# A graph layer on one core: x kept in SBUF through the k/v stage, and the aggregation one step ahead of the dense layers

## Chip, core and metric

The kernel runs on one of the eight cores of one Trainium2 chip. The metric is the device time of one execution in microseconds (us); less is better. TensorE is called PE, VectorE DVE, ScalarE ACT, GpSimd POOL; SP is SyncE, which computes nothing here and only issues DMAs.

## What is computed

```
xn  = layernorm(x)                                # x: 6250 x 256, f32
agg = segment_sum(xn[src], dst)                   # 106250 edges, sorted by dst, self loops included
gin = relu(((1+eps) xn + agg) W1 + b1) W2 + b2
q, k, v = elu(xn Wq + bq)+1, elu(xn Wk + bk)+1, xn Wv + bv      # 8 heads of 32
mix = (q (k^T v) / (q sum(k) + 1e-6)) Wo + bo     # k^T v runs over all nodes
x1  = x + gin + mix
t   = layernorm(x1)
p   = softmax(t Wr^T); the 2 largest, scaled to sum 1 -> combine (6250 x 8)
out = x1 + t + sum_e combine_e * (gelu(t We1_e + be1) We2_e + be2)      # 8 experts
```

## The kernel before

Nodes are cut into 49 tiles of 128 rows (the last has 106); two tiles make a superstep, of which there are 25. There are three stages.

**Table stage.** SP loads x in batches of eight tiles into two buffers (`load_x`). DVE takes the statistics of a batch (L1234, L1237) and works out scale and bias of each row in some fifteen small instructions that wait for one another (`scales`, L1239 to L1246). ACT normalizes each tile (L715) and writes the f16 upper half of its table row, scaled by 2048 (L711); DVE writes the lower half, the rest (L1253). For each batch SP stores the normalized rows (`xn_scratch`, L513) and the table rows (`table_scratch`, L519), and loads the next pair of weight matrices (L495). Every weight is held as two parts: ACT copies the upper one out of the staging buffer (L682) and POOL subtracts it to give the lower one (L613). Between batches, DVE finds where each tile's edges begin (`control_chunks`, L1177 to L1187, then, with rows that POOL fetches by an indirect DMA at L618, `control_edges`, L1194 to L1217).

**Mix stage (k and v).** For each tile ACT loads its normalized rows back from DRAM (L676), PE transposes them (L903), projects them to k and v (L915) and adds k^T v into PSUM two tiles later (L925); ACT and DVE do the splits, the biases, Exp and the features (L731, L742, L744, L1325, L1332, L1340). A table of numbers, `BESIDE`, puts other work behind certain tiles: `w n i` splits piece i of weight pair n (ACT L688, DVE L1312) and loads the next pair, `hot s u` makes the one-hot matrices of tile u of superstep s (L1280), `agg s u` sums that tile's edges on PE (L878). So tiles 0 to 3 are aggregated here, behind tiles 9, 19, 27 and 37.

**Main loop.** `main_program` walks through `ORDER` once per step, on every engine. A name belongs to one of four stages, and `AHEAD` says which superstep the stage works on in step n: "a" (load x, one-hots, edge sums, h) n+2, "p" (load xn) n+1, "g" (q, the two layers of the graph part, norm, router) n, "m" (the experts) n-1. There are 26 steps, 0 to 25.

Beside all this, POOL fetches the table rows of the edges: 18 indirect DMAs per tile (L624) of 128 rows each, into a ring that holds two tiles. The gathers of tile t+2 wait until PE has summed tile t. They begin when the whole table lies in DRAM (`table_complete`).

## Time and profile before

| | us |
|---|---|
| median of 3 runs | 1390.94 |
| lowest and highest run | 1387.83, 1394.35 |
| the profiled execution | 1388.58 |
| its span in the profile | 1386.7 |

| engine | busy, us | share of the span |
|---|---|---|
| PE | 1195.1 | 86% |
| DVE | 979.0 | 71% |
| POOL | 887.4 | 64% |
| ACT | 704.6 | 51% |

A share is a mean over stages that differ: the table stage has next to no PE, the end of the span no POOL. "Busy" on POOL counts an indirect DMA's descriptor work and not the time in which its next one is issued, so that an engine at 64% may still have no room. The mean granted clock is 0.963 of full speed.

### The profile page before, as it was taken

What the parts mean: (1) busy time and instruction counts of PE and PEld (TensorE: products, weight loads), DVE (VectorE), ACT (ScalarE), POOL (GpSimd) and SP (SyncE); (2) the same over time, 40 slices, a digit from 0 to 9 for tenths busy, and PEclk for the clock granted to TensorE, in tenths of its full rate; (3) what the DMA queues carried; (4) which work ended last, traced back from release to release, by engine and by line L of the source; (5) the groups of instructions that cost most, each with busy time, mean ns of one, the idle gap of its engine ahead of it and who ended that gap; (6) DMA issues with size and microseconds to landing.
All of it is one profiled execution on the core that took longest, in us unless ns stands there. A gap on an engine that the chain in (4) does not pass through costs nothing.

```text
span 1386.7 us, 27664 instructions
## 1 busy us (share of the span) xinstructions
PE 1195.1 (86%) x8447; PEld 1034.8 (75%) x8447; DVE 979.0 (71%) x3393; ACT 704.6 (51%) x1413; POOL 887.4 (64%) x916
## 2 busy tenths in 40 slices
PE   0037997879999998999899889989999899899997
PEld 0025776669877987887788778878888788788887
DVE  7967655665777676776777677768767777687664
ACT  4654443345535553555456545644555355546554
POOL 1237775377777777777777777777777777772000
PEclk9999999898999998999899999999999999999999
DMA  9875553234444443444344434444444444441000
GB/s 282 283 242 171 157 149 114 76 109 132 128 119 123 133 125 112 131 133 122 111 134 133 119 114 136 130 121 126 127 127 131 113 132 132 118 125 53 20 12 12
DMA packets 116955, 175.67 MB, mean 127 GB/s; under 512 B 32219, under 2 KB 88371, under 8 KB 116914
## 3 DMA queue, kind: packets, MB, share of 16 engines
q0 software_dynamic: 42400, 115.71, 28.9%
q10 hardware_dynamic: 35964, 33.61, 8.1%
q1 hardware_dynamic: 38550, 25.85, 6.2%
q8 instruction: 20, 0.33, 0.1%
q14 instruction: 21, 0.17, 0.0%
HBM read 155.89 MB, written 19.20 MB: 126 GB/s over the span
## 4 chain that ended last, share of the span: by engine, by line
PE 73%; DVE 11%; DMA 5%; ACT 4%; issue 4%; POOL 2%; SPq 0%; ACTq 0%; DVEq 0%; POOLq 0%
PE bank L961 23%; PE bank L948 22%; PE bank L878 14%; PE bank L915 3%; PE bank L974 3%; DMA area<-xn_scratch 2%; PE bank L1071 2%; POOL ring L624 2%; DMA ring<-table_scratch,idx_stage 2%; DVE onehot L1280 2%; PE bank L1007 2%; PE bank L1039 1%; DVE area L1392 1%; DVE ring L1253 1%; ACT wkv L777 1%
## 5 line engine op out<-in xcount | busy, mean ns | idle before, releaser
L624 POOL DMA_INDIRECT ring<-table_scratch,idx_stage x882 | 865.2, 981 | 304.4 <-issue 267.6
L961 PE MATMUL bank<-we,wkv 128*128 128x256 f32 (+1 forms) x2352 | 341.4, 296 | 7.3 <-DVE wkv L1351 4.6
L961 PEld LDWEIGHTS bank<-we,wkv 128*128 128x128 f32 (+1 forms) x2352 | 307.9, 195 | 22.0 <-ACT wkv L777 9.4
L948 PE MATMUL bank<-tokT,we 128*128 128x256 f32 (+1 forms) x2400 | 320.8, 285 | 0.0
L948 PEld LDWEIGHTS bank<-tokT,we 128*128 128x128 f32 x2400 | 299.7, 192 | 0.0
L878 PE MATMUL bank<-ring,onehot 128*128 128x512 f16 x882 | 229.3, 401 | 59.0 <-DMA ring<-table_scratch,idx_stage 25.5
L1351 DVE TENSOR_TENSOR wkv<-area,wkv 128x512 fp32r<-128x512 f32 (+1 forms) x200 | 135.5, 678 | 149.0 <-ACT wkv L777 148.3
L771 ACT ACTIVATE area<-bank,be 128x256 f32<-128x256 f32 (+1 forms) x400 | 164.8, 463 | 70.7 <-PE bank L948 70.2
L878 PEld LDWEIGHTS bank<-ring,onehot 128*128 128x128 f16 x882 | 78.3, 101 | 146.9 <-DVE onehot L1280 37.8
L1392 DVE SCALAR_TENSOR_TENSOR area<-bank,comb,area 128x256 f32<-128x256 f32 (+1 forms) x392 | 169.0, 471 | 17.3 <-PE bank L961 16.9
L1280 DVE TENSOR_SCALAR onehot<-iota_h,dst_rel 128x128 f16<-128x128 f16 x882 | 159.1, 277 | 3.6
L777 ACT ACTIVATE wkv<-area 128x512 fp32r<-128x512 f32 (+1 forms) x200 | 124.4, 622 | 21.8 <-PE bank L961 16.3
L835 ACT ACTIVATE area<-area,gnm,gy 128x256 f32<-128x256 f32 (+1 forms) x49 | 26.9, 595 | 198.0 <-DVE gnm L1458 198.0
L915 PE MATMUL bank<-wkv,xT 128*128 128x512 f32 (+1 forms) x294 | 83.0, 419 | 0.0
L903 PE MATMUL bank<-ident,area 128*128 128x128 f32 (+1 forms) x98 | 20.5, 292 | 70.5 <-DMA area<-xn_scratch 69.9
L845 ACT ACTIVATE etop<-top,ntop 128x8 f32<-128x8 f32 (+1 forms) x49 | 14.3, 293 | 115.8 <-DVE ntop L1475 115.8
L903 PEld LDWEIGHTS bank<-ident,area 128*128 128x128 f32 (+1 forms) x98 | 11.3, 143 | 76.1 <-POOL we L613 59.6
L974 PE MATMUL bank<-ident,area 128*128 128x128 f32 (+1 forms) x392 | 58.3, 282 | 6.5 <-ACT area L835 3.4
L771 ACT ACT_TABLE_LOAD x49 | 62.9, 1283 | 0.9
L793 ACT ACTIVATE xT<-bank 128x512 fp32r<-128x512 f32 (+1 forms) x25 | 14.7, 589 | 93.5 <-PE bank L974 93.5
L915 PEld LDWEIGHTS bank<-wkv,xT 128*128 128x128 f32 (+1 forms) x294 | 53.0, 194 | 9.9 <-issue 0.4
L1071 PEld LDWEIGHTS bank<-wr,tokT 128*128 128x128 f32 (+1 forms) x294 | 47.6, 241 | 9.3 <-issue 5.0
(153 smaller groups left out, 1530.7 us busy)
## 6 DMA issues: line engine op xcount, KB each, us to landing
ring<-table_scratch,idx_stage POOLq DMA_INDIRECT x882
area<-xn_scratch ACTq DMA_DIRECT2D x48, 256.0 KB
area<-in_x SPq DMA_DIRECT2D x12, 512.0 KB, 7.4
table_scratch<-ring SPq DMA_DIRECT2D x6, 1024.0 KB, 6.8
area<-xn_scratch ACTq DMA_DIRECT2D x48, 128.0 KB
area<-in_x ACTq DMA_DIRECT2D x24, 256.0 KB
out<-area ACTq DMA_DIRECT2D x24, 256.0 KB
xn_scratch<-area SPq DMA_DIRECT2D x3, 1024.0 KB
```

The costliest lines, as they stand in the source:

```text
L624: pool.indirect_dma_start(out=ring[:, u, j, :].bitcast(F32), out_offset=None, in_=table_d.bitcast(F32), in_offset=bass.IndirectOffsetOnAxi ...
L771: last = act.activation(tokens(gact[:, i % 2], s)[:, half], tokens(halves(ps_l1[i % 2]), s)[:, half], ACT.Gelu, bias=be1[:, i, half:half + 1])
L777: act.activation(tokens(gT[:, i % 2, 0], s), tokens(gact[:, i % 2], s), ACT.Copy).then_inc(c_ghi.sem, 1)
L878: return pe.matmul(ps_agg[:, :], onehot[:, u, j, :], ring[:, u, j, :], start=j == 0, stop=j == J - 1)
L915: last = pe.matmul(ps_kvp[u][0:r, :], mxT[:, u, ap, k, 0:r], wkv[:, wp, k, :], start=n == 0, stop=n == len(PASSES) * KH - 1)
L948: last = pe.matmul(tokens(halves(bank_), s)[:, half], weight[:, wp, k, half * P:(half + 1) * P], tokens(act_parts[:, ap], s)[:, k], start= ...
L961: last = pe.matmul(halves(bank_)[0:r, t, :], act_parts[:, ap, k, t * P:t * P + r], weight[:, wp, k, :], start=n == 0, stop=n == len(pairs) ...
L974: last = pe.transpose(halves(bank_)[:, k, t * P:t * P + r], src[0:r, t, k * P:(k + 1) * P], ident[0:r, 0:r])
L1071: last = pe.matmul(ps_g[1][0:r, t * NE:(t + 1) * NE], tokT[:, v, ap, k, t * P:t * P + r], wr[:, wp, k, :], start=n == 0, stop=n == len(PAS ...
L1280: last = dve.tensor_scalar(onehot[:, u, j, :], iota_h[:, :], dst_rel[:, u, j:j + 1], None, ALU.is_equal)
L1351: return dve.tensor_tensor(tokens(parts_[:, 1], s), tokens(whole, s), tokens(parts_[:, 0], s).bitcast(F32), ALU.subtract)
L1392: last = dve.scalar_tensor_tensor(out=acc[0:r, v, t, :], in0=halves(ps_l2[i % 2])[0:r, t, :], scalar=comb[0:r, v, t, i:i + 1], in1=acc[0:r ...
```

## The change

The normalized x of all 49 tiles stays in SBUF, in a tensor `lx` that lies in the space of the expert weights `we`. All loads of x are issued at the start, and the scales are worked out for four groups of tiles instead of seven batches. POOL computes the table's lower half. The mix stage transposes out of `lx`; its rows go to DRAM after the table is complete, on SP's queue, since the main loop still reads them there. As `we` is occupied until then, the expert weights are split beside the mix stage, pair n after the tiles that lie in its place have been transposed and stored. The bias of v leaves the tiles and is added once, by way of k's sum, to k^T v. Stage "a" works on superstep n+1 in step n; step 0 has no edge sums left to do, and those of the last superstep come one step later.

The diff, cut to its core:

```diff
+LN_GROUPS = [(0, 8), (8, 16), (16, 32), (32, TILES)]
+LN_MOST = max(b - a for a, b in LN_GROUPS)

+        with nc.sbuf_tensor("lx", [P, TILES, D], F32) as lx:
+            pass
+        we = sb("we", [P, NE * 4 * KH * D], F32R)
...
         STAGE = {key: stage for stage, keys in STAGE.items() for key in keys}
-        AHEAD = {"a": 2, "p": 1, "g": 0, "m": -1}
+        AHEAD = {"a": 1, "p": 1, "g": 0, "m": -1}
         LOOP_FROM = 2
+        BESIDE_STEPS = 2
...
                     s = n + ahead
-                    if not (isinstance(n, int) and not 0 <= s < STEPS):
-                        stage_fn(key, s, [int(n) for n in arg], (u + ahead) % 2)
+                    if isinstance(n, int) and not (BESIDE_STEPS if STAGE[key] == "a" else 0) <= s < STEPS:
+                        continue
...
-        EARLY_W = 7
-        BESIDE = {j: [f"w {EARLY_W + j // 2} {j % 2}"] for j in range(2 * (len(weights) - EARLY_W))}
-        BESIDE[3] += ["loadxa 0", "hot 0 0"]
-        BESIDE[5] += ["hot 0 1"]
-        BESIDE.update({9: ["agg 0 0", "hot 1 0"], 19: ["agg 0 1", "loadxa 1", "hot 1 1"], 27: ["agg 1 0"], 37: ["agg 1 1"]})
+        EARLY_W = 3
+        BESIDE = {1: ["w 3 0"], 3: ["w 3 1"]}
+        for n in range(EARLY_W + 1, len(weights)):
+            freed = LB * (n - EARLY_W)
+            for i in range(2):
+                BESIDE.setdefault(min(freed + 2 * i, TILES - 1), []).append(f"w {n} {i}")
+        for j, names in {6: ["loadxa 0", "hot 0 0"], 13: ["agg 0 0"], 14: ["hot 0 1"], 23: ["agg 0 1", "loadxa 1"],
+                         24: ["hot 1 0"], 33: ["agg 1 0"], 34: ["hot 1 1"], 43: ["agg 1 1"]}.items():
+            BESIDE[j] = BESIDE.get(j, []) + names
...
-            load_x(1, 1)
+            for half in range(2):
+                cut_ = slice(half * LB // 2, (half + 1) * LB // 2)
+                sp.dma_start(lx[:, cut_, :], ln_batch(x_d, 0)[:, cut_]).then_inc(s_lx[half], 16)
+            sp.dma_start(ln_x(1), ln_batch(x_d, 1)).then_inc(s_lx[2], 16)

             sp.dma_start(d_cur, dst_d[0:P * CHUNKS].rearrange("(p c) -> p c", p=P)).then_inc(s_dst, 16)
             sp.dma_start(d_next, dst_d[1:P * CHUNKS + 1].rearrange("(p c) -> p c", p=P)).then_inc(s_dst, 16)
...
+
+            sp.wait_ge(s_lzero, 1)
+            sp.dma_start(ln_x(LBATCHES), ln_batch(x_d, LBATCHES)).then_inc(s_lx[LBATCHES + 1], 16)
+            load_w(0)
             for b in range(LBATCHES + 1):
                 last = b == LBATCHES
-                load_x(b + 2, 0)
-                sp.wait_ge(s_lxn, ln_tiles(b))
-                sp.dma_start(batch(xn_d, b), lxn[b % 2][0:LAST_ROWS, 0, :] if last else lxn[b % 2]
-                             ).then_inc(s_lout[b % 2], 16)
-                load_x(b + 2, 1)
                 sp.wait_ge(s_llo, ln_tiles(b))
-                sp.dma_start(batch(table_d, b), rows16).then_inc(s_lout[b % 2], 16)
-                load_w(b + 2)
...
+                sp.dma_start(ln_batch(table_d, b), rows16).then_inc(s_lout[b % 2], 16)
+                if b == 1:
+                    load_w(1)
+                elif b == 2:
+                    load_w(2)
...
             with sp.If(extra < 1):
                 table_complete()
+            sp.wait_ge(s_lxn, TILES)
+            for b in range(LBATCHES + 1):
+                sp.dma_start(ln_batch(xn_d, b), ln_x(b)).then_inc(s_xst[b], 16)
+                if b == 1:
+                    load_w(EARLY_W)
+            load_w(EARLY_W + 1)
+            sp.dma_start(wo[:, :, :], w["wo"].rearrange("(k p) n -> p k n", p=P)).then_inc(s_wo, 16)
             pair_program(sp, indices, 2)
...
+            def weight_lo(n):
+
                 pool.wait_ge(s_whi, PIECES[n + 1])
                 for (lo, whole), (hi, _) in zip(parts(n, 1), parts(n, 0)):
                     pool.tensor_tensor(out=lo, in0=whole, in1=hi.bitcast(F32), op=ALU.subtract).then_inc(s_wlo, 1)
-                if n == 1:
+
+            def table_lo(tile):
+
+                t, b = tile % LB, tile // LB
+                pool.wait_ge(s_lhi, tile + 1)
+                pool.tensor_tensor(out=ltab[:, b % 2, t, 1, :], in0=lx[:, tile, :], in1=ltab[:, b % 2, t, 0, :],
+                                   op=ALU.subtract).then_inc(s_llo, 1)
+
+            for tile in range(TILES):
+                table_lo(tile)
+                if tile == 2 * LB - 1:

                     pool.wait_ge(s_ctlchain, CTL_CHUNKS)
                     for n in range(2):
...
                             bounds_check=CHUNKS, oob_is_err=False).then_inc(s_row[n], 16)
+                elif tile == 3 * LB - 1:
+                    weight_lo(0)
+                elif tile == 5 * LB - 1:
+                    weight_lo(1)
...
             def weight_beside(n, i):

                 act.wait_ge(s_wload[n % 2], 16 * loaded_pieces(n))
+                if n > EARLY_W and i == 0:
+
+                    b = n - EARLY_W - 1
+                    act.wait_ge(s_mt, ln_tiles(b))
+                    act.wait_ge(s_xst[b], 16)
                 act.activation(hi, whole, ACT.Copy).then_inc(s_whi, 1)
...
+            def table_hi(tile):
+                t, b = tile % LB, tile // LB
+                if t == 0 and b >= 2:
+
+                    act.wait_ge(s_lout[b % 2], 16 * (b // 2))
+                act.wait_ge(s_lxn, tile + 1)
+                act.activation(ltab[:, b % 2, t, 0, :], lx[:, tile, :], ACT.Copy).then_inc(s_lhi, 1)
+
+            for n, (first, stop) in enumerate(LN_GROUPS):
+                act.wait_ge(s_lrs, n + 1)
+                for tile in range(first, stop):
+                    act.activation(lx[:, tile, :], lx[:, tile, :], ACT.Identity,
+                                   bias=lnm[:, tile:tile + 1], scale=lrs[:, tile:tile + 1]).then_inc(s_lxn, 1)
+                    if tile > first:
+                        table_hi(tile - 1)
+                    if tile == 3 * LB - 2:
+                        weight_hi(0)
+                    elif tile == 5 * LB - 2:
+                        weight_hi(1)
+                table_hi(stop - 1)
+            weight_hi(2)
             act.wait_ge(s_bias, 160)
             act.activation(wr[:, 0], wr_f[:, :, :], ACT.Copy).then_inc(s_wrs, 1)
...
+                act.wait_ge(s_kb, j + 1)
                 wait_tile(act, s_kf, j - 1)
                 act.activation(kr[0:r, u, :], kb[0:r, u, :], ACT.Relu, scale=-1.0).then_inc(s_kr, 1)
                 act.wait_ge(s_kr, j + 1)
                 act.activation(kr[0:r, u, :], kr[0:r, u, :], ACT.Exp, scale=-1.0).then_inc(s_ke, 1)

+                wait_tile(act, s_kva, j - 1)
+                act.activation(vf[0:r, u, :, 0:P], halves(ps_kvp[u])[0:r, 1, :].rearrange("p (k c) -> p k c", k=KH),
+                               ACT.Copy).then_inc(s_vf, 1)
                 elif key == "gelu":
                     c_l1.wait(act, s, i + 1)
-
-                    c_glo.wait(act, s, i - 1)
                     for half in range(KH):
-                        last = act.activation(tokens(gact[:, i % 2], s)[:, half], tokens(halves(ps_l1[i % 2]), s)[:, half],
+                        last = act.activation(tokens(halves(ps_l1[i % 2]), s)[:, half], tokens(halves(ps_l1[i % 2]), s)[:, half],
                                               ACT.Gelu, bias=be1[:, i, half:half + 1])
                     last.then_inc(c_g.sem, 1)
                     c_g.wait(act, s, i + 1)

                     c_l2.wait(act, s, i - 1)
-                    act.activation(tokens(gT[:, i % 2, 0], s), tokens(gact[:, i % 2], s), ACT.Copy).then_inc(c_ghi.sem, 1)
+                    act.activation(tokens(gT[:, i % 2, 0], s), tokens(halves(ps_l1[i % 2]), s), ACT.Copy).then_inc(c_ghi.sem, 1)
...
-                if isinstance(j, int):
-                    pe.wait_ge(s_mxn[u], 16 * (j // 2 + 1))
-                else:
-                    pe.wait_ge(s_mxn[u], j * 8 + (16 - 8 * u))
-
                 wait_tile(pe, s_mlo, j - 1)
                 for k in range(KH):
-                    last = pe.transpose(halves(ps_mt[u])[:, k, 0:r], mxn[0:r, u, k * P:(k + 1) * P], ident[0:r, 0:r])
+                    last = pe.transpose(halves(ps_mt[u])[:, k, 0:r], lx[0:r, j, k * P:(k + 1) * P], ident[0:r, 0:r])
                 last.then_inc(s_mt, 1)
...
                         c_khi.wait(pe, s, 1)
                         c_klo.wait(pe, s, 1)

-                    c_g.wait(pe, s, i - 1)
+                    c_ghi.wait(pe, s, i - 1)
+                    c_glo.wait(pe, s, i - 1)
                     product_T(ps_l1[i % 2], we1[:, :, i], tokT[:, v], s).then_inc(c_l1.sem, 1)
             pe.wait_ge(s_wlo, PIECES[1])
             pe.wait_ge(s_kv1, 2)
+            pe.wait_ge(s_lxn, TILES)
             transposes_mix(0, 0)
...
+            def tile_stats(tile):
+
+                if tile % LB == 0 or tile == LB // 2:
+                    dve.wait_ge(s_lx[tile // LB + (tile > 0)], 16)
+                dve.bn_stats(lstat[:, tile, :], lx[:, tile, :]).then_inc(s_lstat, 1)
+
...
-            for b in range(LBATCHES + 1):
-                lo_tiles += [(b, t) for t in range(batch_size(b)[1])]
-                if b < LBATCHES:
-                    scales(b + 1)
-                while lo_tiles:
-                    table_lo(*lo_tiles.pop(0))
-                if b in between:
-                    between[b]()
+            between = {0: [control_chunks], 1: [control_edges], 3: [control_most, small_values]}
+            for tile in range(*LN_GROUPS[0]):
+                tile_stats(tile)
+            for n, (first, stop) in enumerate(LN_GROUPS):
+                if n + 1 < len(LN_GROUPS):
+                    stats_left += range(*LN_GROUPS[n + 1])
+                scales(first, stop)
+                while stats_left:
+                    tile_stats(stats_left.pop(0))
+                for step in between.get(n, []):
+                    step()
             for k in range(KH):
-                dve.tensor_tensor(kvm[:, k, :], ps_kva[k][:, 0:P], headmask[:, :], ALU.mult)
                 last = dve.tensor_copy(ksum[:, k:k + 1], ps_kva[k][:, P:P + 1])
             last.then_inc(s_kvx, 1)
             dve.wait_ge(s_kvx, 1)
+            for k in range(KH):
+                last = dve.scalar_tensor_tensor(out=kvm[:, k, :], in0=bkv[:, 1, k * P:(k + 1) * P], scalar=ksum[:, k:k + 1],
+                                                in1=ps_kva[k][:, 0:P], op0=ALU.mult, op1=ALU.add)
+            last.then_inc(s_kvx, 1)
+            dve.wait_ge(s_kvx, 2)
+            for k in range(KH):
+                last = dve.tensor_tensor(kvm[:, k, :], kvm[:, k, :], headmask[:, :], ALU.mult)
+            last.then_inc(s_kvx, 1)
             for k in range(KH):
```

How this moves instructions, at three places. On PE, the end of the mix stage and the main loop's step 0, before (L1104 is the output product, L974 a transpose, L948 and L961 dense products, L1039 the normalizer, L878 an edge sum, L1071 the router):

```order
L1039 MATMUL bank<-ksm,area 128x4 x4
L974 MATMUL bank<-ident,area 128x128 x4
L878 MATMUL bank<-ring,onehot 128x512 x6
L961 MATMUL bank<-wg,rTs 128x256 x6
L961 MATMUL bank<-kvwo,qTs 128x256 x6
L961 MATMUL bank<-wg,rTs 128x256 x6
L961 MATMUL bank<-kvwo,qTs 128x256 x6
L878 MATMUL bank<-ring,onehot 128x512 x12
L974 MATMUL bank<-ident,area 128x128 x4
L878 MATMUL bank<-ring,onehot 128x512 x6
L1071 MATMUL bank<-wr,tokT 128x8 x12
L878 MATMUL bank<-ring,onehot 128x512 x12
```

and after (the same operations as L976, L1042, L950, L963, L1075):

```order
L1042 MATMUL bank<-ksm,area 128x4 x4
L976 MATMUL bank<-ident,area 128x128 x4
L963 MATMUL bank<-wg,rTs 128x256 x6
L963 MATMUL bank<-kvwo,qTs 128x256 x6
L963 MATMUL bank<-wg,rTs 128x256 x6
L963 MATMUL bank<-kvwo,qTs 128x256 x6
L976 MATMUL bank<-ident,area 128x128 x4
L1075 MATMUL bank<-wr,tokT 128x8 x12
L976 MATMUL bank<-ident,area 128x128 x8
```

The edge sums of step 0 are gone; those of tiles 4 and 5 come in step 1.

On SP's queue, the last two batches of the table stage and what follows, before:

```order
L513 DMA xn_scratch<-onehot 128x8x256
L519 DMA table_scratch<-ring 128x8x512
L495 DMA stage_w<-in_we 128x2x256 x2
L513 DMA xn_scratch<-area 106x256
L519 DMA table_scratch<-ring 106x512
L495 DMA stage_w<-in_we 128x2x256 x2
```

and after, from the index loads of the first tiles on (the stores of xn are L567, weight loads L480):

```order
L557 DMA idx_stage<-in_src 128x18
L558 DMA dst_stage<-in_dst 128x18
L563 COMPARE_AND_BRANCH
L563 UNCONDITIONAL_BRANCH
L567 DMA xn_scratch<-lx 128x8x256 x2
L480 DMA stage_w<-in_we 128x2x256 x2
L567 DMA xn_scratch<-lx 128x8x256 x4
L567 DMA xn_scratch<-lx 106x256
L480 DMA stage_w<-in_we 128x2x256 x2
L571 DMA wo<-in_wo 128x2x256
```

Loads of weights stood behind the store of one batch each; now the first pair of expert weights stands behind two of the seven xn stores and the second behind all seven.

On POOL, between its constants and the first gather, before (L613 splits weights, L618 fetches rows of dst):

```order
L613 TENSOR_TENSOR wkv<-stage_w,wkv 128x2x256 x2
L613 TENSOR_TENSOR wq<-stage_w,wq 128x512
L613 TENSOR_TENSOR wg<-stage_w,wg 128x512
L618 DMA ring<-in_dst,row_i 49x128 x2
L613 TENSOR_TENSOR wg<-stage_w,wg 128x512
L613 TENSOR_TENSOR we<-stage_w,we 128x512 x8
```

and after (L614 is the table's lower half, L608 a weight split, L623 the fetch):

```order
L614 TENSOR_TENSOR ring<-lx,ring 128x256 x16
L623 DMA ring<-in_dst,row_i 49x128 x2
L614 TENSOR_TENSOR ring<-lx,ring 128x256 x8
L608 TENSOR_TENSOR wkv<-stage_w,wkv 128x2x256 x2
L614 TENSOR_TENSOR ring<-lx,ring 128x256 x16
L608 TENSOR_TENSOR wq<-stage_w,wq 128x512
L608 TENSOR_TENSOR wg<-stage_w,wg 128x512
L614 TENSOR_TENSOR ring<-lx,ring 128x256 x9
L608 TENSOR_TENSOR wg<-stage_w,wg 128x512
```

POOL took no part in the table and now makes its lower half in all 49 tiles, with the fetch of dst behind the sixteenth; the eight splits of expert weights left it.

## Rows read from the trace of the kernel before

**Rows 1.** Windows by stage: from:to, us, then PE, PEld, DVE, ACT, POOL, PEclk, DMA, GB/s.

```profile
0.00:87.10 87.10, 0.30 (x2) 0.24 (x2) 69.12 (x272) 48.08 (x113) 21.06 (x34) 1.00 0.90 288
87.10:239.10 152.00, 129.82 (x666) 98.44 (x666) 94.60 (x296) 63.55 (x156) 104.67 (x109) 0.99 0.52 153
239.10:260.60 21.50, 17.77 (x86) 13.44 (x86) 12.00 (x46) 5.39 (x10) 0.00 (x0) 0.70 0.12 34
260.60:1257.90 997.30, 934.14 (x6798) 816.17 (x6799) 725.77 (x2540) 519.68 (x991) 761.63 (x774) 0.96 0.44 125
1257.90:1386.70 128.80, 113.03 (x897) 106.46 (x896) 77.53 (x241) 67.92 (x144) 0.00 (x0) 0.98 0.05 16
```

**Rows 2.** Groups on POOL, 260.6 to 1257.9: busy us, mean ns, idle before.

```profile
L624 POOL DMA_INDIRECT ring<-table_scratch,idx_stage x774 | 761.6, 984 | 264.1 <-issue 227.3 <-PE bank L878 36.8
```

**Rows 3.** Timeline of POOL: start, duration, what; idle before it and its releaser.

```profile
95.97 0.98 POOL L624 DMA_INDIRECT ring<-table_scratch,idx_stage  x1 [7.75 <-issue]
...
260.68 0.94 POOL L624 DMA_INDIRECT ring<-table_scratch,idx_stage  x1 [28.56 <-PE bank L878]
...
1256.87 0.95 POOL L624 DMA_INDIRECT ring<-table_scratch,idx_stage  x1 [0.30 <-issue]
```

**Rows 4.** Timeline of PE in steps 0 and 1, and where steps 23 and 24 begin.

```profile
265.71 1.58 PE L1071 MATMUL bank<-wr,tokT 128*128 128x8 f32 x12
...
269.76 1.04 PE L974 MATMUL bank<-ident,area 128*128 128x128 f32 x8
...
295.44 1.47 PE L878 MATMUL bank<-ring,onehot 128*128 128x512 f16 x6
...
1288.05 1.04 PE L974 MATMUL bank<-ident,area 128*128 128x128 f32 x8
...
1328.15 0.53 PE L974 MATMUL bank<-ident,area 106*128 106x106 f32 x4
```

**Rows 5.** Timeline of DVE in the table stage.

```profile
14.96 1.41 DVE L1234 BATCH_NORM_STATS2 lstat<-area 128x6 f32<-128x256 f32 x4 [1.19 <-DMA area<-in_x]
...
25.03 0.16 DVE L1246 SCALAR_TENSOR_TENSOR lnm<-lmv,ly 128x8 f32<-128x8 f32 x1
...
30.67 0.16 DVE L1187 CAST row_i<-cs 49x2 int32<-49x2 f32 x1
...
49.32 0.27 DVE L1194 TENSOR_SCALAR ring<-ring,cs 49x128 f32<-49x128 int32 x1
...
51.77 0.15 DVE L1217 TENSOR_SCALAR ctl_i<-cs 49x1 int32<-49x1 f32 x1
...
69.45 1.12 DVE L1127 SCALAR_TENSOR_TENSOR lt<-lt,lv 128x8 f32<-128x8 f32 x1
```

**Rows 6.** Timeline of ACT in the table stage, around one batch.

```profile
61.69 1.09 ACT L715 ACTIVATE area<-area,lnm,lrs 128x256 f32<-128x256 f32 x2 [4.72 <-DVE lnm L1246]
...
68.08 1.13 ACT L682 ACTIVATE we<-stage_w 128x512 fp32r<-128x512 f32 x2
```

**Rows 7.** Timeline of POOL in the table stage: two weight splits.

```profile
69.29 2.48 POOL L613 TENSOR_TENSOR we<-stage_w,we 128x512 fp32r<-128x512 f32 x2 [8.73 <-ACT we L682]
```

**Rows 8.** Timeline of SP: the last table store is issued.

```profile
85.09 0.25 SPq L519 DMA_DIRECT2D table_scratch<-ring  x1
```

**Rows 9.** Timeline of PE in the mix stage: L925 of two neighbouring tiles, and the last.

```profile
137.61 0.61 PE L925 MATMUL bank<-area 128*128 128x129 f32 x4
...
139.67 0.61 PE L925 MATMUL bank<-area 128*128 128x129 f32 x4
...
233.66 0.71 PE L925 MATMUL bank<-area 106*128 106x129 f32 x4 [0.31 <-DVE area L1340]
```

**Rows 10.** DMA issues of weights: KB each, median us from issue to landing.

```profile
stage_w<-in_we SPq DMA_DIRECT2D x12, 256.0 KB, 5.3
stage_w<-in_we ACTq DMA_DIRECT2D x4, 256.0 KB, 3.6
```

**Rows 11.** Windows: 5 us of the mix stage with gathers and reads of xn.

```profile
100.00:105.00 5.00, 3.35 (x18) 2.42 (x17) 4.51 (x18) 2.10 (x5) 3.78 (x5) 1.00 0.95 303
```

More of the change, by code:

```diff
@@ L377, in gps_layer @@
         weights = [([w["wk"], w["wv"]], "kv"), ([w["wq"], w["wg1"]], "q1"), ([w["wg2"]], "g2")]
-        weights += [([w["we1"][e], w["we2"][e]], e) for e in range(NE)]
+        weights += [([w["we1"][e], w["we2"][e]], e) for e in (NE - 1, *range(NE - 1))]
         PIECES = [0]
@@ L407, in hook @@
                             stage_fn("h", n, [int(arg[1])], n % 2)
-            end = (TILES - 1 - MIX_AHEAD) // 2 * 2
-            j = 0
-            while j < TILES:
-                stop = min([t + 1 for t in BESIDE if t >= j] + [end])
-                if MIX_LOOP <= j < end and stop - j >= 4:
-                    with eng.Fori(j // 2, stop // 2) as turn:
-                        tile_fn(turn * 2, 0)
-                        tile_fn(turn * 2 + 1, 1)
-                    j = stop
-                else:
-                    tile_fn(j, j % 2)
-                    j += 1
-                hook(j - 1)
+            for j in range(TILES):
+                tile_fn(j, j % 2)
+                hook(j)
         def pair_program(eng, tile_fn, start=0):
@@ L608, in _ @@
             pool.wait_ge(s_const, 9 + P // HD)
-            for n in range(EARLY_W):
+            def weight_lo(n):
                 pool.wait_ge(s_whi, PIECES[n + 1])
@@ L810, in stage @@
                     c_w1.wait(act, s, 1)
-                    c_rlo.wait(act, s, 0)
                     for half in range(KH):
-                        last = act.activation(tokens(rT, s)[:, half], tokens(halves(ps_g[0]), s)[:, half], ACT.Relu,
+                        last = act.activation(tokens(halves(ps_g[0]), s)[:, half], tokens(halves(ps_g[0]), s)[:, half], ACT.Relu,
                                               bias=bg1[:, half:half + 1])
@@ L818, in stage @@
                     c_o.wait(act, s, 0)
[L819 removed]
+                    act.activation(tokens(rTs[:, 0], s), tokens(halves(ps_g[0]), s), ACT.Copy).then_inc(c_rhi.sem, 1)
                 elif key == "spread":
@@ L828, in stage @@
                     c_qs.wait(act, s, 1)
-                    act.activation(tokens(qTs[:, 0], s), tokens(qs, s), ACT.Copy).then_inc(c_qhi.sem, 1)
+                    c_o.wait(act, s, 0)
+                    act.activation(tokens(qTs[:, 0], s), tokens(halves(ps_g[1]), s), ACT.Copy).then_inc(c_qhi.sem, 1)
                 elif key == "tok":
```

201 lines of the change are left out of this document (70 added, 131 removed).

## Prediction

> **What bounds the kernel now.** I read the span by stages first [rows 1]: a table stage with no PE to speak of (87.1), the mix stage (152.0), a short start of the main loop (21.5), then 997.3 in which PE is busy for 934 and POOL for 762, and an end of 128.8 in which POOL does nothing. By these shares PE looks like the bound of the long stage. The group of the gathers says otherwise [rows 2]: 774 of them, 984 ns each, and 264.1 of idle time before them. Of that, 28.56 belongs to the first one [rows 3], which waited for an edge sum; the other 235.5 are "issue", 0.30 for each gather. 774 x (0.984 + 0.304) = 997, the whole stretch: POOL never waits for anything that the profile shows. A tile costs it 18 x 1.288 = 23.2, a step 46.4, while PE is busy 934 of 997, so 43.5 of the 46.4, and fills the rest with waits. So the main loop runs at the pace of the gathers, and the span is the sum of three: the moment at which the gathers start again (260.7), 997.2, and the end behind the last of them (128.8): 1386.7. The profiled execution took 1388.58, 1.9 more than its span, and lies 2.4 under the median, 1390.94.
>
> Before 260.68 POOL had gathered six tiles and stood still, as tile 6 needs the ring space of tile 4, whose sum PE made in step 0, 21.6 after the main loop's start at 239.1 [rows 1, 3].
>
> **The change, part by part.** The long stretch is the same 774 gathers at the same price. What changes is what lies ahead of it and behind it.
>
> *The end.* The sum of tile 48 is in step 22 now and in step 23 after the change; behind it stand one step fewer. Step 23 lasts from 1288.05 to 1328.15 [rows 4], so 40.1 go: 128.8 - 40.1 = 88.7.
>
> *The restart.* With one step ahead, tile 4 is summed in step 1. Step 0 lasted 30.7 (239.1 to 269.76) and had 36 matmuls of edge sums in it, which go. Its router ends at 267.29, 28.2 after the start; if all sums before the router lay in waits, it stays 28.2, if none did, 24 of them at 1.47 per six take 5.9 off: 22.3. PE was busy 17.8 of the first 21.5 there, so they partly filled waits; I take 26.5. In step 1 the first tile's sum ends at 296.91, 27.2 after the step's beginning. So the gathers start again 53.7 after the main loop's start and not 21.6: 32.1 later. POOL, which nothing else holds, idles for it.
>
> *The table stage.* ACT, with 0.80 per tile ((68.08 - 61.69) / 8, both halves, [rows 6]), becomes its pace: 49 x 0.80 = 39.2, and four weight copies of 0.57 are 2.3. Its start: the second batch's statistics now stand between the steps of the first group's scales, and these rows landed at 14.96 [rows 5]; 2.5 later is 17.5. Two gaps: `control_chunks` (25.19 to 30.83, 5.6) lies between the first and second group's scales, and ACT's eight tiles, 6.4, cover about what the chain itself takes (at most 8.8, 16.37 to 25.19, with the lower halves between its steps, [rows 5]), so I count 6 as open. Then `control_edges` (49.32 to 51.92, 2.6) must wait for POOL's two fetches, which now stand behind the table's lower halves of 16 tiles; on DVE it stands ahead of the third group's scales. Two fetches at 0.98, a landing under 3.6 (the weights' in [rows 10]), 2.6, and the chain for 16 tiles, about 7 by the 8.8 above, leave ACT idle for 15, an estimate. Together 17.5 + 39.2 + 2.3 + 6 + 15 = 80, where PE's mix stage starts (it waits for all of xn) against 87.1.
>
> The lower half on POOL is not in the trace. The nearest is the weight split of twice the width, 1.24 [rows 7]; half of that is 0.62, under ACT's 0.80, and hidden. Bounds: 0.27, as a 128-wide DVE instruction [rows 5], and 1.24. A DVE instruction of 128x8 beside such a split took 1.12 [rows 5], where another of its form took 0.16: the two engines do hold each other up. The Trainium skill (GPSIMD Engine Reference, "Key points") says that POOL shares its SBUF interfaces with DVE and collides with DVE instructions that have two inputs in SBUF, and that elementwise work is about twice as fast on DVE. The trace agrees on the collision; by the rule the move is wrong, and it would make the second rival below likelier.
>
> *The mix stage.* Now 152.0: 49 tiles at 2.06 (139.67 - 137.61, [rows 9]) are 101; four edge sums of three groups of 1.47 are 17.6; from the last accumulation (234.37) to the loop 4.7; the other 28.7 are the start and waits, with DMA engines 95% busy and PE 3.35 of 5.0 in a stretch like the one at 100 [rows 11]. The reads of xn and the eight splits in the first tiles go; one-hot bursts and the cold start stay. I take 15 of the 28.7; bounds 0 and 28.7.
>
> New waits: ACT must split the first expert pair after tile 1. Its load stands on SP's queue behind the table's end and two stores of xn, 1 MB each. The table's end follows its last store, as now, by at most 10.9 (85.09 to 95.97, [rows 3, 8]), so at about 89; 2.5 MB at 303 GB/s at best [rows 11] land at 98. ACT stands at this wait from 84 with the features of the next tiles behind it, and PE runs out of work two tiles later, at 88: 10 lost. The second pair (after tile 8) stands behind all stores: 7.4 MB from 89 on, at 303 GB/s 24, at 178 (303 less the loop's 125) 42; I take 36, so 125, where PE would run dry at about 117: 8 lost, bounds 0 and 13. The last two pairs are split after tile 48, with a load between them: 3.6 [rows 10], two copies of 0.57, two subtractions of 1.24, some 7.9, and the bias in k^T v some 0.6. The mix stage is then 101 + 17.6 + 15 + 18 + 4.7 + 8.5 = 164.8, and the main loop starts at 244.8, 5.7 later.
>
> Whether loads wait for stores ahead of them is a question of the queue. The trace has loads on SP's queue, among stores, at 5.3 and on ACT's at 3.6 [rows 10], so a store ahead costs something, but the two are not far apart. The Trainium skill (DMA: Bandwidth & Descriptors, "Queues, rings and completion order") says that each engine has one ring per queue and consumes its descriptors in ring order, so that a load waits until everything ahead of it on SP's queue has been taken up: by it the 18 are due; without it they fall, which is the first rival.
>
> The other edits (gelu, router and relu in place, v's bias) exchange waits of a microsecond in a stage that POOL paces, with 2.9 per step between PE's 43.5 and POOL's 46.4 as their cover; without it, 26 x 1 = 26.
>
> **Sum.** 244.8 + 53.7 + 997.2 + 88.7 = 1384.4, with 1.9 outside the span 1386.3, against 1388.58: 2.3 less, which is nothing. On the median 1388.6, so 1389. The forecast is no change that can be measured; a measurement of this kernel can tell about 0.5%, 7 us, so 1384 to 1398. The likeliest case by itself spans 1380 to 1400, by the bounds of the mix stage's start.
>
> **Rivals.** *The loads come through.* If weight loads land in 3.6 to 5.3 as now though stores stand ahead, PE loses nothing in the mix stage: 1389 - 18 = 1371. For it: nothing in the trace waits for such a load that long. Against it: 7.4 MB must pass somewhere, and the stretch at 100 shows DMA full with less.
>
> *POOL becomes the table's pace.* If a lower half takes 1.24, POOL falls behind ACT by 0.44 per tile, 33 tiles in the last two groups: 14.5; ACT waits for it, as a table buffer is free only when its store has landed, and table, first gather and the loads behind it come later. With the collisions on DVE's scales 16 in all: 1389 + 16 = 1405, slower. It decides from 0.80 per tile on. For it: 1.12 against 0.16 beside POOL's work. Against it: DVE does far less in that stage once the lower half is off it (69 busy of 87 now).
>
> *The end does not get shorter.* If step 24 stretches by what step 23 gives up, with the sum of tile 48, h and the norm in one row behind the last gather, the restart's 32 and the 5.7 stay unpaid: 1389 + 40 = 1429. Against it: in the end as it is, with all sums done early, PE is busy 113 of 128.8 [rows 1], so the dense work sets its length and not a wait behind a sum.
>
> **Chances.** Forecast 0.42, of which 0.29 within 0.5%, 0.08 faster and 0.05 slower; loads come through 0.27 (0.25 faster, 0.02 within); POOL as pace 0.21 (0.20 slower, 0.01 within); no shorter end 0.10 (slower). Together faster 0.33, same 0.32, slower 0.35. The range, 1368 to 1410, takes in the first two rivals and leaves out the third and the tails of the others.
>
> **What would show it.** Right: gathers start at about 88, pause from some 227 to 298, then run without a wait to some 1296, and 89 follow; PE idle near the fourth and eleventh tile of the mix stage, released by ACT, which waits for a weight load; POOL's lower half under 0.80. Wrong: a gap between gathers inside the loop (PE or DMA paces it, and the restart costs less than 32), a mix stage under 150, a table stage over 90, or an end over 100.

## The result, and the profile after

The change makes the kernel faster: 1382.22 us against 1395.05, medians of 19 runs each; the ratio is 0.9913, with a 95% interval of 0.9898 to 0.9929. The forecast was no change, at 1389, in a range of 1368 to 1410.

The profiled execution of after has a span of 1382.7, 4.0 less than before's 1386.7. The medians are 12.8 apart, in part because before's profiled execution, 1388.58, is among its quickest (1387.83 to 1403.03) and after's, 1384.86, is not. The traces are therefore used for where the time lies, and the ratios for how much it is.

First the windows by stage (from:to, us, then PE, PEld, DVE, ACT, POOL, PEclk, DMA, GB/s), to be laid beside [rows 1]: table stage, mix stage, main loop up to the gathers' restart, the gathers, the end.

```profile
0.00:82.58 82.58, 0.30 (x3) 0.28 (x3) 37.01 (x176) 42.29 (x102) 39.22 (x71) 1.00 0.55 177
82.58:252.02 169.44, 133.52 (x667) 105.16 (x667) 86.36 (x258) 81.29 (x217) 108.65 (x114) 0.89 0.52 161
252.02:311.30 59.28, 47.58 (x293) 42.49 (x294) 32.16 (x112) 23.61 (x46) 0.00 (x0) 0.77 0.08 23
311.30:1289.30 978.00, 926.98 (x6841) 812.05 (x6840) 726.47 (x2546) 511.34 (x994) 740.39 (x774) 0.98 0.45 128
1289.30:1382.70 93.40, 82.16 (x649) 77.20 (x649) 53.76 (x168) 46.35 (x105) 0.00 (x0) 0.98 0.05 15
```

The gathers' stretch is 978.0 and was 997.2 (the window of 997.3 in [rows 1] begins a little before the first of them), with the same 774 gathers. Ahead of it everything is longer, behind it 35.4 are gone. Here are the group of the gathers in that stretch, and the first of them on POOL's timeline, which answer to [rows 2, 3]:

```profile
L635 POOL DMA_INDIRECT ring<-table_scratch,idx_stage x774 | 740.4, 957 | 298.5 <-issue 234.3 <-PE bank L884 64.2
```

```profile
311.31 0.94 POOL L635 DMA_INDIRECT ring<-table_scratch,idx_stage  x1 [60.91 <-PE bank L884]
```

One gather takes 957 ns in place of 984; the 0.30 between two of them is as it was. 774 x 0.027 = 21; two waits for an edge sum, of 1.3 and 1.35, take 2 of it back. They start again at 311.31 (before: 260.68). So from trace to trace: 50.6 later, 19.2 shorter, 35.4 less behind, -4.0 in all.

Why a gather is cheaper shows where one was dear. In the trace of before 83 of the 774 took over 1 us and cost 28.9 beyond 0.945 each; after, 37 and 7.7. One of the 83, on POOL's timeline of before, and what DVE did at that moment:

```profile
403.25 1.58 POOL L624 DMA_INDIRECT ring<-table_scratch,idx_stage  x1 [0.30 <-issue]
```

```profile
403.33 0.68 DVE L1351 TENSOR_TENSOR wkv<-area,wkv 128x512 fp32r<-128x512 f32 x1
```

The gather is 0.63 longer than its 0.95. The DVE instruction (0.68) is the lower half of gelu, which reads two tensors in SBUF; it began 0.08 after the gather. Falling into a gather is not enough to hold it up, though. A lower half that begins later in one costs nothing, as here, 0.62 after the start:

```profile
273.71 0.95 POOL L624 DMA_INDIRECT ring<-table_scratch,idx_stage  x1 [0.30 <-issue]
```

```profile
274.33 0.69 DVE L1351 TENSOR_TENSOR wkv<-area,wkv 128x512 fp32r<-128x512 f32 x1 [0.86 <-ACT wkv L777]
```

Laid against each other over the whole stretch, the two timelines show what counts: whether the DVE instruction is running some 0.12 us after the gather's start. Of the 83 dear gathers 82 have at that moment a DVE instruction of 128x512 with two SBUF inputs, 73 of them the lower half of gelu; 66 of the 82 instructions had begun before the gather, none later than 0.08 after its start. Each of these gathers is longer by what was left of the instruction at that moment, to within some 0.01. The 118 lower halves of gelu that began between 0.12 and 0.94 after the start of a gather not held up otherwise left it at 0.96 or less, and took 0.69 themselves, as they do when no gather runs. Near the start itself it isn't sharp: of the instructions begun from 0.05 before it to 0.08 after it, five cost nothing.

After the change the same line reads one tensor from PSUM (`wkv<-bank,wkv`), as gelu is done in place there. Here is one that runs across the start of a gather:

```profile
401.18 0.95 POOL L635 DMA_INDIRECT ring<-table_scratch,idx_stage  x1 [0.30 <-issue]
```

```profile
400.83 0.69 DVE L1339 TENSOR_TENSOR wkv<-bank,wkv 128x512 fp32r<-128x512 f32 x1 [0.42 <-ACT wkv L783]
```

In the trace of after, over 150 gathers have such an instruction of 128x512 with one input in PSUM, and none with two in SBUF, running at that moment, and the longest of them took 0.96. What is left of dear gathers there lies beside two other instructions with two SBUF inputs, the output bias added to x (5.2) and the sum of x1 and t (2.4).

In the stages ahead, ACT's timeline shows the two waits for weight loads, and PE's what they cost it:

```profile
103.24 0.63 ACT L698 ACTIVATE we<-stage_w 128x512 fp32r<-128x512 f32 x1 [9.92 <-DMA stage_w<-in_we]
...
125.33 0.63 ACT L698 ACTIVATE we<-stage_w 128x512 fp32r<-128x512 f32 x1 [4.59 <-DMA stage_w<-in_we]
```

```profile
105.64 1.23 PE L927 MATMUL bank<-area 128*128 128x129 f32 x4 [10.09 <-DVE area L1328]
...
127.73 1.23 PE L927 MATMUL bank<-area 128*128 128x129 f32 x4 [4.35 <-DVE area L1328]
...
244.33 1.23 PE L927 MATMUL bank<-area 106*128 106x129 f32 x4 [6.37 <-DVE area L1328]
```

Each of these groups of four follows a pause and takes 1.23, where it takes 0.61 in the midst of the stage ([rows 9]). The granted clock behind the first pause is 0.50 (the number before the last two), the lower of PE's two levels, 1.2 GHz:

```profile
105.64:108.50 2.86, 2.86 (x10) 2.57 (x11) 1.74 (x4) 2.24 (x7) 2.25 (x3) 0.50 1.07 389
```

Over the whole stage it is 0.89 and was 0.99. The third wait is the last pair of expert weights at the stage's end. DMA issues of the stretch 80 to 140 (KB each, median us to landing), beside [rows 10]:

```profile
xn_scratch<-lx SPq DMA_DIRECT2D x6, 1024.0 KB, 12.7
...
stage_w<-in_we SPq DMA_DIRECT2D x4, 256.0 KB, 8.8
```

### The profile page after: what moved, and what is told of

It reads as the page before. It is cut to its first block, busy times and chain, and to the rows that moved or that the text cites. A ratio compares the mean times of both kernels' runs of the same rounds, so it can differ in the third digit from the quotient of the medians.

```text
span 1382.7 us, 27184 instructions
## 1 busy us (share of the span) xinstructions
PE 1190.5 (86%) x8447; PEld 1037.2 (75%) x8447; DVE 935.8 (68%) x3259; ACT 704.9 (51%) x1462; POOL 888.3 (64%) x958
## 4 chain that ended last, share of the span: by engine, by line
POOL 37%; PE 32%; issue 17%; DVE 5%; DMA 4%; ACT 4%; SPq 2%; POOLq 0%; ACTq 0%; DVEq 0%
POOL ring L635 36%; PE bank L963 9%; PE bank L950 9%; PE bank L884 5%; PE bank L917 3%; PE bank L927 1%; PE bank L1075 1%; SPq L567 1%; ACT lx L716 1%; DMA stage_w<-in_we 1%; PE bank L976 1%; DMA lx<-in_x 1%; DMA ring<-table_scratch,idx_stage 1%; DVE lstat L1234 1%; DVE onehot L1271 1%
## 5 line engine op out<-in xcount | busy, mean ns | idle before, releaser
L635 POOL DMA_INDIRECT ring<-table_scratch,idx_stage x882 | 845.0, 958 | 357.6 <-issue 272.5
L963 PE MATMUL bank<-we,wkv 128*128 128x256 f32 (+1 forms) x2352 | 337.9, 294 | 9.1 <-DVE wkv L1339 6.1
L963 PEld LDWEIGHTS bank<-we,wkv 128*128 128x128 f32 (+1 forms) x2352 | 304.3, 193 | 27.0 <-issue 11.6
L950 PE MATMUL bank<-tokT,we 128*128 128x256 f32 (+1 forms) x2400 | 319.8, 284 | 0.0
L950 PEld LDWEIGHTS bank<-tokT,we 128*128 128x128 f32 x2400 | 298.9, 191 | 0.0
L884 PE MATMUL bank<-ring,onehot 128*128 128x512 f16 x882 | 219.5, 387 | 30.3 <-DVE onehot L1271 13.9
L1339 DVE TENSOR_TENSOR wkv<-bank,wkv 128x512 fp32r<-128x512 f32 (+1 forms) x200 | 135.1, 676 | 134.9 <-ACT wkv L783 134.9
L777 ACT ACTIVATE bank<-bank,be 128x256 f32<-128x256 f32 (+1 forms) x400 | 160.0, 439 | 76.2 <-PE bank L950 75.7
L783 ACT ACTIVATE wkv<-bank 128x512 fp32r<-128x512 f32 (+1 forms) x200 | 117.6, 588 | 24.1 <-PE bank L963 17.0
L904 PE MATMUL bank<-ident,lx 128*128 128x128 f32 (+1 forms) x98 | 20.3, 297 | 59.9 <-ACT lx L716 59.9
L976 PE MATMUL bank<-ident,area 128*128 128x128 f32 (+1 forms) x392 | 59.3, 285 | 9.0 <-ACT area L841 5.4
L917 PEld LDWEIGHTS bank<-wkv,xT 128*128 128x128 f32 (+1 forms) x294 | 56.3, 206 | 12.8 <-issue 2.5
L927 PE MATMUL bank<-area 128*128 128x129 f32 (+1 forms) x196 | 34.0, 300 | 30.1 <-DVE area L1328 30.1
L904 PEld LDWEIGHTS bank<-ident,lx 128*128 128x128 f32 (+1 forms) x98 | 13.8, 156 | 61.3 <-issue 60.3
L851 ACT ACTIVATE etop<-top,ntop 128x8 f32<-128x8 f32 (+1 forms) x49 | 14.3, 293 | 89.1 <-DVE ntop L1463 89.1
L927 PEld LDWEIGHTS bank<-area 128*128 128x128 f32 (+1 forms) x196 | 31.7, 209 | 37.2 <-DVE area L1328 33.5
## 6 DMA issues: line engine op xcount, KB each, us to landing
xn_scratch<-lx SPq DMA_DIRECT2D x6, 1024.0 KB, 12.7
```

The costliest lines, as they stand in the source:

```text
L635: pool.indirect_dma_start(out=ring[:, u, j, :].bitcast(F32), out_offset=None, in_=table_d.bitcast(F32), in_offset=bass.IndirectOffsetOnAxi ...
L777: last = act.activation(tokens(halves(ps_l1[i % 2]), s)[:, half], tokens(halves(ps_l1[i % 2]), s)[:, half], ACT.Gelu, bias=be1[:, i, half: ...
L783: act.activation(tokens(gT[:, i % 2, 0], s), tokens(halves(ps_l1[i % 2]), s), ACT.Copy).then_inc(c_ghi.sem, 1)
L884: return pe.matmul(ps_agg[:, :], onehot[:, u, j, :], ring[:, u, j, :], start=j == 0, stop=j == J - 1)
L917: last = pe.matmul(ps_kvp[u][0:r, :], mxT[:, u, ap, k, 0:r], wkv[:, wp, k, :], start=n == 0, stop=n == len(PASSES) * KH - 1)
L927: last = pe.matmul(ps_kva[k][:, 0:P + 1], kf[0:r, u, k * P:(k + 1) * P], vf[0:r, u, k, 0:P + 1], start=isinstance(j, int) and j == 0, stop ...
```

## The experiments

Two theories stood for the cheaper gathers. A: DVE instructions that read two SBUF tensors hold a gather up, and the edits in place took most of them out of the main loop. B: the aggregation's new place in the steps moved one-hots and sums against the gathers. Each ratio is to the kernel before, with its 95% interval. The last three columns are from one profiled execution each.

| kernel | ratio | gathers restart | their stretch | behind it |
|---|---|---|---|---|
| before | 1 | 260.7 | 997.2 | 128.8 |
| after | 0.9913 (0.9898 to 0.9929) | 311.3 | 978.0 | 93.4 |
| e1_gelu_sbuf | 0.9982 (0.9963 to 1.0) | 311.9 | 985.6 | 93.5 |
| e2_before_gelu_psum | 0.9834 (0.9817 to 0.9851) | 261.2 | 976.9 | 130.2 |
| e3_two_ahead | 0.9914 (0.9894 to 0.9935) | 273.4 | 975.2 | 129.8 |
| e4_loads_first | 0.9813 (0.9795 to 0.9832) | 293.4 | 976.2 | 98.9 |
| e5_before_all_psum | 0.9815 (0.9783 to 0.9848) | 259.9 | 971.4 | 130.5 |
| e6_control_later | 0.9842 (0.9809 to 0.9875) | 299.3 | 976.6 | 89.1 |
| e7_together | 0.9729 (0.9686 to 0.9772) | 283.7 | 976.3 | 89.3 |
| e8_together_two_ahead | 0.9701 (0.9669 to 0.9733) | 243.2 | 974.2 | 129.3 |
| e9_bias_in_psum | 0.9708 (0.9673 to 0.9743) | 282.3 | 975.3 | 90.5 |

**e1: after, with gelu's output in SBUF again.** The diffs of this section are cut to their core; waits that go with an edit are left out.

```diff
...
-                        last = act.activation(tokens(halves(ps_l1[i % 2]), s)[:, half], tokens(halves(ps_l1[i % 2]), s)[:, half],
+                        last = act.activation(tokens(gact[:, i % 2], s)[:, half], tokens(halves(ps_l1[i % 2]), s)[:, half],
...
-                    lo_part(gT[:, i % 2], halves(ps_l1[i % 2]), s).then_inc(c_glo.sem, 1)
+                    lo_part(gT[:, i % 2], gact[:, i % 2], s).then_inc(c_glo.sem, 1)
...
```

> The changed kernel, but gelu writes SBUF again, so that DVE's lower half of it reads two SBUF tensors (200 instructions of 128x512) as before the change. Theory A (a gather is held up by DVE instructions with two SBUF inputs, and moving gelu to PSUM took most of these away): the gathers' mean goes from 0.946 us in the main loop back to about 0.98, their stretch from 978 to about 995, and the time rises by 12 to 19 us, to about 1.003 of the kernel before. Rival B (the cheaper gathers come from the aggregation's new place in the steps, which moves one-hots and sums against them): gathers stay at 0.946 to 0.958 and the time stays at about 0.991 of the kernel before.

Seven in a thousand slower than after, some 10 us, and 0.9982 of before: most of the gain is gone, and what is left is hardly to be told from no change. The stretch grew by 7.6, not by the expected 17; 59 gathers took over 1 us and cost 16.8, all of them beside the lower half of gelu. (The 0.946 of the expectation is the gathers' median after the change; their mean was 0.957.)

**e2: before, with gelu in place in PSUM, and nothing else.** The edit is that of e1 the other way round, in the kernel before.

> The kernel before, with one edit: gelu in place in PSUM. Theory A: the gathers' mean falls from 0.984 to 0.96 or less, their stretch from 997 to about 980, and the time falls by 12 to 19 us, to about 0.988 of the kernel before. Rival B: nothing moves, ratio within 0.997 to 1.003.

1.7% faster: more than the whole change under study. The groups of the gathers in their stretches, of e1 and then of e2 (busy, mean ns, idle before):

```profile
L636 POOL DMA_INDIRECT ring<-table_scratch,idx_stage x774 | 750.1, 969 | 297.1 <-issue 231.6 <-PE bank L887 65.4
```

```profile
L624 POOL DMA_INDIRECT ring<-table_scratch,idx_stage x774 | 741.4, 958 | 264.3 <-issue 234.9 <-PE bank L876 29.5
```

In e2 the aggregation is two steps ahead, x is read back as before, and yet the gather costs 958 and 31 are left over 1 us (8.8). Theory A holds for the price; B can't explain this fall, as nothing was moved.

**e3: after, with the aggregation two steps ahead.**

```diff
-        AHEAD = {"a": 1, "p": 1, "g": 0, "m": -1}
+        AHEAD = {"a": 2, "p": 1, "g": 0, "m": -1}
```

> The changed kernel with the aggregation two steps ahead as before. If the main loop is paced by the gathers, they start again about 37 us earlier (274 in place of 311) and the end behind the last gather is about 35 longer (128 in place of 93): time within 5 us of the changed kernel, about 0.99 of the kernel before; gathers keep their price of theory A, 0.946 to 0.958. Rival B: the gathers' price goes back to 0.98 and the time rises by some 17 us. Rival C (the loop is paced by PE, and the shorter end is a plain gain): slower than the changed kernel by 30 or more.

As the gather-paced sum wants it: 0.9914 against 0.9913, restart 37.9 earlier, 36.4 more behind, the price of a gather the same (954). So the step of the title that looks largest is worth nothing that can be measured here, and C is out: PE does not set the pace. POOL stood still for 23.50 ahead of the restart, where it was 60.91 in after.

**e4: after, with the first two weight pairs loaded ahead of the stores of xn.**

```diff
+            load_w(EARLY_W)
+            load_w(EARLY_W + 1)
             for b in range(LBATCHES + 1):
                 sp.dma_start(ln_batch(xn_d, b), ln_x(b)).then_inc(s_xst[b], 16)
-                if b == 1:
-                    load_w(EARLY_W)
-            load_w(EARLY_W + 1)
```

> The changed kernel with the loads of the first two pairs of expert weights ahead of the stores of xn on SP's queue. If the two waits of the mix stage (10.1 and 4.4 us of idle PE, and the lower clock behind the first) come from the loads' place in that queue, the main loop starts 12 to 16 us earlier and so does the end: about 0.981 of the kernel before. Rival: the stores, now later, take over as what ACT waits for after the eighth tile, or the gathers beside them slow down: less than 5 us gained.

1.0% under after, as expected: some 14. The restart is 17.9 earlier; behind the last gather this execution lost 5.5 of it, at a granted clock of 0.90 (0.98 in after). Over 80 to 140 again, the same loads land in 4.0 and stood at 8.8 behind the stores, while the stores take 15.5 (12.7):

```profile
xn_scratch<-lx SPq DMA_DIRECT2D x6, 1024.0 KB, 15.5
...
stage_w<-in_we SPq DMA_DIRECT2D x4, 256.0 KB, 4.0
```

**e5: before, with gelu, relu and the scaled q in place in PSUM.** Three edits like e2's, the other two for relu and q.

> The kernel before with gelu, the graph layer's relu and the scaled q all in place in PSUM, so that none of DVE's lower halves in the main loop reads two SBUF tensors. With gelu alone 15 of the 31 gathers that still took over 1 us lay beside the lower halves of q and relu and cost 4.1 us. If two SBUF inputs are what holds a gather up, these go: the gathers' stretch falls from 977 to about 973, and the time is 0.980 to 0.983 of the kernel before. Rival: the rest comes from other instructions that move up to the same place: stretch and time as with gelu alone (0.983).

The stretch falls to 971.4 and the gathers over 1 us to 15 (3.1): those beside the lower halves of q and relu are gone, and none of the 15 lies beside a lower half. The ratio, 0.9815, can't be told from e2's with these intervals. These three edits alone are worth about 1.9%; if the parts add up, the rest of the change takes about 1% back (0.9913 / 0.9815 = 1.010). The traces agree: restart and end together cost 50.6 - 35.4 = 15.2. The router in place and v's bias have no run of their own.

**e6: after, with the search for the tiles' first edges one group later.**

```diff
-            between = {0: [control_chunks], 1: [control_edges], 3: [control_most, small_values]}
+            between = {1: [control_chunks], 2: [control_edges], 3: [control_most, small_values]}
...
+                if n:
+                    dve.wait_ge(s_lrs, n)
```

> The changed kernel with the search for the tiles' first edges one group of scales later on DVE (control_chunks behind the second group's scales, control_edges behind the third's). ACT's idle time in the table stage, 5.6 before the second group and 15.7 before the third, falls under 4 in all; PE's first transpose of the mix stage comes at 62 to 66 in place of 82.6, the main loop starts 14 to 20 earlier, and the time is about 0.979 of the kernel before. Rival: the table stage is then held by the loads of x or by the table's stores (two buffers), and less than 8 us come through.

0.7% under after, some 10, and not the 0.979 that was expected. ACT's idle time ahead of the second and third group, after and then e6:

```profile
32.33 1.09 ACT L716 ACTIVATE lx<-lx,lnm,lrs 128x256 f32<-128x256 f32 x2 [5.55 <-DVE lnm L1245]
...
54.55 1.09 ACT L716 ACTIVATE lx<-lx,lnm,lrs 128x256 f32<-128x256 f32 x2 [15.74 <-DVE lnm L1245]
```

```profile
29.44 1.09 ACT L716 ACTIVATE lx<-lx,lnm,lrs 128x256 f32<-128x256 f32 x2 [3.54 <-DVE lnm L1245]
...
42.94 1.09 ACT L716 ACTIVATE lx<-lx,lnm,lrs 128x256 f32<-128x256 f32 x2 [7.01 <-DVE lnm L1245]
```

The waits fell from 21.3 to 10.6, not under 4. Ahead of the second group the chain of scales began 1.65 late, as DVE waited for x, and took 7.7, while ACT's eight tiles cover 6.5. Ahead of the third, most of the 7.01 is `control_chunks` again, which now runs on DVE from 30.32 to 36.53, between the scales of the second group and those of the third: the edit moved it from one gap to the next. What fell came through: the restart is 12 earlier.

**e7: e4 and e6 together, and the end of the mix stage.** The last pair is loaded three tiles earlier, and the pair before it is split behind tile 47.

```diff
+                BESIDE.setdefault(min(freed + 2 * i, TILES - 1) if n < len(weights) - 2 else freed - 1 if n < len(weights) - 1
+                                  else TILES - 1, []).append(f"w {n} {i}")
+        BESIDE.setdefault(TILES - 4, []).append(f"w {len(weights) - 1} 2")
...
```

> The changed kernel with the loads of expert weights ahead of the stores, the search for the first edges one group later, and the last pair of expert weights loaded three tiles earlier, the pair before it split one tile earlier. If all that lies ahead of the gathers' restart counts in full: 14 of the loads, some 17 of the table stage, 4 at the end of the mix stage, so 35 under the changed kernel, 0.966 of the kernel before, and the gathers start again at about 275 in place of 311. Rival: PE, 927 of 978 busy in the main loop, becomes the pace once the gathers are ahead, and under 25 come through (0.973 or more).

0.9729, and 0.974 (0.9696 to 0.9784) in a second measurement: faster than before, after and e5. The restart is 27.6 earlier than after's, not 36, and the stretch no longer than after's 978.0, so PE as the pace, the rival's reason, shows nowhere in it, though the ratio lies where the rival put it. What is missing was not gained ahead of it: the table stage is 11.2 shorter, not 17, and the mix stage, 153.5, is no shorter than e4's 151.8, though the wait at its end fell from 6.4 to 2.3.

> The kernel of the three edits together once more, as the measure for the next two on the same chip: 0.973 of the kernel before, as measured; gathers' stretch about 976.

The second measurement's profiled execution has a stretch of 976.9 but 98.9 behind it, with a granted clock of 0.90 there and not 0.99: 9.6 of the 10.0 by which its span is longer than the first's. The end of e4, 98.9 as well, had the same 0.90.

**e8: e7, with the aggregation two steps ahead.** The edit is e3's.

> The three edits together, with the aggregation two steps ahead. The gathers start again some 37 us earlier and some 36 lie more behind the last: within 5 us of the same kernel with one step (0.969 to 0.977 of the kernel before). Rival: with one step ahead the gathers' pause is a real loss, since PE has room, and two steps ahead are faster by over 10 us; or the opposite by as much.

The restart is 40.5 earlier and the end 40.0 longer. As in e3, there is no difference that these intervals can show.

**e9: e7, with the output bias added in PSUM.**

```diff
-                    dve.tensor_tensor(cut(xs, s), cut(xs, s), bout[0:r, :].rearrange("p (o c) -> p o c", o=1).broadcast_to([r, nt, D]),
-                                      ALU.add).then_inc(c_xb.sem, 1)
...
+                        dve.tensor_tensor(halves(ps_out[t])[0:r, t, :], halves(ps_out[t])[0:r, t, :], bout[0:r, :],
+                                          ALU.add).then_inc(c_xb.sem, 1)
```

> The three edits together, and the output bias added to the layer's product in PSUM in place of to the x that was loaded (two SBUF tensors, 128x512, once per step; 12 gathers over 1 us lay beside it, 4.5 us). If two SBUF inputs hold gathers up wherever they are, the stretch of the gathers falls by about 4, to 972, and the time by 2 to 5 us (0.969 to 0.971 of the kernel before). Rival: the longer chain behind the product (0.4 us twice per step, on the way to the experts) costs PE as much: no change, or slower by 2 to 10 us.

The dear gathers beside that instruction are gone (14 in e7's trace, which cost 3.9), and the cost over 1 us falls from 6.0 to 4.1, as others take some of it; the stretch falls by 1.0, not 4. The ratio can't be told from e7's. This one decides nothing.

## Why the prediction was wrong, point by point

- *"The long stretch is the same 774 gathers at the same price."* The step that failed. The price fell from 1.288 to 1.264 with the issue, 19.2 in the traces. The sum counted the gathers' idle time and took their mean, 984, for what a gather costs; it is a mean over some 690 of 0.95 and 83 that were held up, and a change of what DVE does beside them was not held to be able to move it.
- *"The other edits (gelu, router and relu in place, v's bias) exchange waits of a microsecond"*, at nothing. These are where it comes from: they were costed by their waits, not by what their operands do to POOL. e2 and e5 give 0.983 for gelu alone and 0.982 for gelu, relu and q; the router and v's bias were not run alone. The prediction had the collision in hand, 1.12 against 0.16 beside a weight split [rows 5, 7], weighed it for one instruction moved to POOL, and did not ask which DVE instructions run beside the 774 gathers that it had found to be the bound. The Trainium skill (SBUF — State Buffer, "SBUF: two separate sides") says that a DVE instruction with two SBUF inputs and a POOL instruction that reads SBUF share a port pair as an exclusive lock: whichever starts first has it for its whole length, and the other is blocked. The trace agrees on one side: a gather, which takes its indices from SBUF (`idx_stage`), waits until such a DVE instruction ends if it is running 0.12 after its start, 0.63 more beside one of 0.68. On the other side it differs: a DVE instruction that begins 0.12 or more into a gather takes 0.69 as ever, so the gather doesn't block it.
- *Restart at 298.* 311.3, 13 late, in three parts. The table stage 82.6 (80): its gaps were 5.55 and 15.74, forecast as 6 and 15, but ACT began at 20.3 and not at 17.5. The mix stage 169.4 (164.8): the waits for loads 10.1 and 4.4 (10 and 8), at the end 6.4, and a clock of 0.89 that the sum left at full. From the main loop's start to the restart 59.3 (53.7), at a clock of 0.77. POOL's pause, due from 227, began at 250.4.
- *Step 23 less at the end, 40.1.* 35.4: the end is 93.4 (88.7). That what a step ahead costs at the restart is paid back at the end was right, by e3.
- *Loads wait for the stores ahead on SP's queue.* Right, by e4. The Trainium skill (DMA: Bandwidth & Descriptors, "Queues, rings and completion order") says that the descriptors of a ring are consumed in its order. The trace agrees: 8.8 behind stores and 4.0 ahead of them.
- *POOL's lower half at 0.62, hidden.* 0.668, under ACT's 0.80; the rival at 1.24 did not come. Shortest, median and longest of the 49, in ns:

```profile
L614 POOL TENSOR_TENSOR ring<-lx,ring x49: 662/668/1057, 21.8 to 84.7; 128x256 f16<-128x256 f32 x49
```

- *PE idle near the fourth and eleventh tile, released by ACT.* Idle from 95.6 and from 123.4, released by DVE's features, which waited for ACT: the waits that were forecast, with DVE between ACT and PE.

So the sum came near for the wrong reason. Its span, 1384.4, lies 1.7 over the traced 1382.7, and that is luck: 12.8 too little at the restart and 4.7 too little at the end against 19.2 too much for the gathers. Without the gathers' price the change is no zero either: it cost 15.2 in the traces where the sum had 2.3 to gain, and about 1% by e5. e1, at 0.998, doesn't show that the rest is worth nothing, as its stretch is still 11.6 shorter than before's.

What stays open: gelu in SBUF costs 20 us in the kernel before (28.9 to 8.8 over 1 us in the traces) and 9 in the one after (16.8 to 7.7). As many of its lower halves, 79 in before and 78 in e1, run across the moment that counts; but in before 73 of their gathers were dear, for 26.1 together, and in e1 59, for 16.8. So where they meet the gathers differs, and B has a part in how much is lost; what sets that place no run here separates. Nor do the runs tell which part of the 8.8 us between the traces' and the medians' difference belongs to which stage.

## What to carry to other kernels

When an engine is found to be the pace by its count times its mean duration, look at the spread of that duration before calling it a price: a mean above the usual value says that something holds it up, and that is what an edit elsewhere can change. Cost an edit not only by its own time and waits, but by what its operands share with the engine that sets the pace, and look at when in that engine's instruction the sharing counts. And a load that an engine waits for in order belongs ahead of the stores that nobody waits for.

## What the runs showed of the hardware that was not expected

- A gather that POOL issues takes 0.94 to 0.95 us, and up to 1.58 where a DVE instruction of 128x512 with two SBUF inputs (0.68) is running some 0.12 us after its start; one that begins later in the gather, or reads one input from PSUM, costs it nothing (0.96 at most, over 118 and over 150 gathers). With all three lower halves reading PSUM 15 of 774 are over 1 us and the mean is 951 ns (e5).
- After a pause of 4 to 10 us in the mix stage PE's next matmuls took twice their time (1.23 against 0.61 for four of 128x129), and the granted clock was 0.82 over 90 to 130 in after and 0.96 in e4, where the first pause was 3.7 and the second was gone.
